# The weighted sum of an attention: its first column half as one 512-column product group in two later rounds

### Which function is being tuned?

```python
t = jnp.einsum('pc,bcn->bpn', Wt, xf)      # b = 1, p = 128, n = 1024
p = jnp.einsum('pc,bcn->bpn', Wp, xf)
g = jnp.einsum('pc,bcn->bpn', Wg, xf)
att = jax.nn.softmax(jnp.einsum('bpn,bpm->bnm', t, p), axis=-1)
y = jnp.einsum('bnm,bpm->bpn', att, g)     # the weighted sum
z = jnp.einsum('cp,bpn->bcn', Wz, y).reshape(b, C, h, w)
```

### What was edited?

The first two quarters become one half of 512 columns with the index q = 0, made in the fifth and the sixth round with 12 products in each; the third quarter (now q = 1) stays in the seventh and eighth round, the fourth (now q = 2) behind the rounds. The half lies in one bank (6) as before.

```diff
-        WSUM = (6, 6, 7, 0)
+        WSUM = (6, 7, 0)
...
-                    i = nc.vector.tensor_copy(y2[:, c], ps[:, WSUM[n + 1], qs(n - 1)])
+                    i = nc.vector.tensor_copy(y2[:, c], ps[:, WSUM[n], qs(n - 1)])
...
             def weighted(q, first, last):
+                cols, tiles = (hs(0), HT) if q == 0 else (qs(q + 1), HT + 2 * q)
                 if first == 0:
-                    pe.wait_ge(eth_ready, 4 * (q + 1))
+                    pe.wait_ge(eth_ready, 2 * tiles)
                     if q == 0:
                         pe.wait_ge(g2h_ready, 1)
-                    if q == 2:
+                    if q == 1:
                         pe.wait_ge(rb_ready, 1)
                 for s in range(first, last):
                     n, j = divmod(s, NT)
                     gpart, epart = ((g2_h, et_h), (g2_h, et_l), (g2_l, et_h))[n]
                     if s == NT:
-                        pe.wait_ge(etl_ready, 4 * (q + 1))
+                        pe.wait_ge(etl_ready, 2 * tiles)
                     if q == 0 and s == 2 * NT:
                         pe.wait_ge(g2l_ready, 1)
-                    i = mm(ps[:, WSUM[q], qs(q % 2)], gpart[:, j, :], epart[:, j, qs(q)], start=(s == 0), stop=(s == W_PRODUCTS - 1),
+                    at = cols.start % HALF
+                    i = mm(ps[:, WSUM[q], at:at + cols.stop - cols.start], gpart[:, j, :], epart[:, j, cols], start=(s == 0), stop=(s == W_PRODUCTS - 1),
                            skip_group_check=True)
-                if last == W_PRODUCTS and q > 0:
+                if last == W_PRODUCTS:
                     i.then_inc(y2_done, 1)
...
-                if i >= 2:
-                    q, part = divmod(i - 2, 2)
+                if i >= HT:
+                    q, part = divmod(i - HT, 2)
                     weighted(q, part * W_PRODUCTS // 2, (part + 1) * W_PRODUCTS // 2)
                 if i == HT:
                     row_sums()
             pe.wait_ge(wz2_in, 16)
-            weighted(3, 0, NT)
+            weighted(2, 0, NT)
             layer2_first()
-            weighted(3, NT, W_PRODUCTS)
+            weighted(2, NT, W_PRODUCTS)
```

### What does the profiler show before the change?

How to read it: one execution, slowest core, us unless ns; L and a number is a source line. 1 busy time by engine, 2 the same in 40 slices (tenths; PEclk the granted TensorE clock), 3 DMA queues, 4 the chain that set the end, 5 groups by cost and what they waited for, 6 DMA issues and landing times.

```text
span 89.9 us, 1344 instructions
## 1 busy us (share of the span) xinstructions
PE 81.8 (91%) x452; PEld 62.9 (70%) x452; DVE 65.7 (73%) x155; ACT 51.8 (58%) x97; POOL 32.1 (36%) x48
## 2 busy tenths in 40 slices
PE   3989999999999989999999999999998999999400
PEld 1323857687488868889899999999847888488200
DVE  5767983994695883997477588856899979694930
ACT  4253260994358579996985869700037537796620
POOL 6912356697208006804787725000040000002240
PEclk9999999999999999999999999999999999999985
DMA  2899000000000000000000000000000000000183
GB/s 36 323 396 322 0 0 0 0 0 0 0 4 7 0 0 0 0 0 0 7 4 0 0 0 0 0 7 0 0 0 0 0 0 0 0 0 0 58 299 113
DMA packets 2278, 3.54 MB, mean 39 GB/s; under 512 B 224, under 2 KB 1760, under 8 KB 2272
## 3 DMA queue, kind: packets, MB, share of 16 engines
q1 hardware_dynamic: 2128, 3.31, 10.3%
q10 hardware_dynamic: 144, 0.16, 0.7%
HBM read 2.42 MB, written 1.05 MB: 39 GB/s over the span
## 4 chain that ended last, share of the span: by engine, by line
PE 77%; DVE 8%; DMA 5%; ACT 3%; issue 1%; POOL 1%; ACTq 0%; DVEq 0%
PE ps L1127 13%; PE ps L1206 10%; PE ps L1109 8%; PE ps L1094 7%; PE ps L950 6%; DMA pa<-in_pack_a 5%; PE ps L1086 4%; PE ps L993 3%; PE ps L994 3%; PE ps L999 3%; PE ps L1252 2%; PE ps L983 2%; PE ps L939 2%; PE ps L1041 2%; DVE bn_st L795 2%; PE ps L930 2%
## 5 line engine op out<-in xcount | busy, mean ns | idle before, releaser
L746 DVE TENSOR_REDUCE nmx<-ps 128x1 f32<-128x1024 f32 x8 | 9.8, 1223 | 5.5 <-PE ps L1094 5.4
L524 ACT CAST et_h<-ps 128x512 fp32r<-128x512 f32 x16 | 8.6, 590 | 3.4 <-PE ps L1109 2.9
L630 DVE TENSOR_TENSOR et_l<-ps,et_h 128x512 fp32r<-128x512 f32 x16 | 10.2, 683 | 0.4 <-ACT et_h L524 0.4
L518 ACT ACTIVATE ex<-ps,nmx 128x1024 f32<-128x1024 f32 x8 | 9.1, 1133 | 1.7 <-DVE nmx L746 1.7
L930 PE MATMUL ps<-warm 128*128 128x512 bf16 x24 | 7.8, 467 | 1.4 <-POOL warm L342 1.4
L1109 PE MATMUL ps<-ident,ex 128*128 128x128 f32 x64 | 8.4, 274 | 0.0
L1109 PEld LDWEIGHTS ps<-ident,ex 128*128 128x128 f32 x64 | 7.3, 141 | 1.0 <-issue 0.2
L422 POOL TENSOR_TENSOR v<-x_sb,z 128x512 f32<-128x512 f32 x4 | 5.2, 1308 | 5.1 <-ACT x_sb L530 5.0
L1086 PE MATMUL ps<-p_h,t_h 128*128 128x512 f32 x16 | 6.6, 414 | 0.3 <-ACT ex L518 0.3
L1094 PE MATMUL ps<-p_l,t_h 128*128 128x512 f32 x16 | 6.3, 393 | 0.0
L1094 PE MATMUL ps<-p_h,t_l 128*128 128x512 f32 x16 | 6.3, 391 | 0.0
(11 more groups left out here) (204 smaller groups left out, 207.2 us busy)
## 6 DMA issues: line engine op xcount, KB each, us to landing
x_sb<-in_x SPq DMA_DIRECT2D x2, 512.0 KB, 4.4
out<-z SPq DMA_DIRECT2D x4, 128.0 KB, 2.0
out<-z SPq DMA_DIRECT2D x2, 256.0 KB, 2.5
w2t_sb<-in_w2t SPq DMA_DIRECT2D x1, 384.0 KB, 5.5
w3t_sb<-in_w3t SPq DMA_DIRECT2D x1, 384.0 KB, 5.8
pb<-in_pack_b SPq DMA_DIRECT2D x1, 164.0 KB, 4.9
pa<-in_pack_a ACTq DMA_DIRECT2D x1, 152.0 KB, 4.2
wz_sb<-in_wz2t SPq DMA_DIRECT2D x1, 128.0 KB, 5.3
```

What stands on the lines that cost most here:

```text
L518: nc.scalar.activation(ex[:, i % 2, :], pair(SCORE[i]), ACT.Exp, bias=nmx[:, i:i + 1], accum_out=rsum[:, i:i + 1]).then_inc(ex_done, 1)
L524: nc.scalar.copy(et_h[:, b * HT:(b + 1) * HT, ms(i)], bank(TRANS + b).rearrange("p (j n) -> p j n", j=HT)).then_inc(eth_ready, 1)
L630: return nc.vector.tensor_tensor(dst, src, as32(high), ALU.subtract)
L746: nc.vector.tensor_reduce(nmx[:, i:i + 1], pair(SCORE[i]), axis=AX.X, op=ALU.max, negate=True).then_inc(mx_done, 1)
```

### How long did it take before?

| | before |
|---|---|
| time, median of 3 runs (lowest to highest) | 92.08 us (91.71 to 92.48) |
| profiled execution: its time; span in the trace | 91.88 us; 89.9 us |
| TensorE matmul busy (PE) | 81.8 us, 91% of the span |
| VectorE busy (DVE) | 65.7 us, 73% |
| ScalarE busy (ACT) | 51.8 us, 58% |
| GpSimd busy (POOL) | 32.1 us, 36% |
| chain that ended last | PE 77%, DVE 8%, DMA 5%, ACT 3% |
| granted TensorE clock, mean | 0.983 |

### Faster or slower?

Run time went up by 1.7%.

The kernel became slower: 94.06 us (median of 6 runs, 93.16 to 95.41) against 92.12 us for the kernel before (6 runs, 91.71 to 92.66). The ratio is 1.0174, 95% interval 1.0108 to 1.0241, which is 1.0 to 2.2 us. One disturbed run of 95.41 us counts in the median and is left out of the ratio. The profiled execution took 94.4 us with a span of 92.4 us.

What follows compares the result with a forecast made beforehand. The prediction took TensorE's work and idle time to bound the rounds; 0.95 us and 0.2 us of waits less 0.2 us saved add about 0.95 us, so 92.08 becomes 93.0 us, range 92.3 to 93.6.

Steps and rivals of the forecast that it cites:

- The direction and the first stop: Slower by over 1%: chance 0.49; TensorE stands from 40.76 to about 41.7 us, before round four's gain product, some 0.95 us.
- The second stop: Round five: TensorE's six scores end near 45.8 us and it waits about 0.2 us for the scaled tile, ready near 45.95.
- No room to regain it: From round five TensorE is loaded fully, with longer rounds five and six, and no gap to regain the lost time.
- The saving by the width: The first half's products: four blocks of 1.43 us (5.72) become 24 wide products of 0.23 (5.52), saving 0.2 us.
- the sum is 0.95 + 0.2 - 0.2: Wait for ScalarE's copy, plus wait for the scaled tile, minus the width's saving: about 0.95 us more, passed to the end.
- only 0.5 us ahead of before: After the wait for the copy, TensorE keeps only 0.5 us of lead from the 1.43 us block that left round three.

### Why the prediction missed on size

The main cause of the slowdown is that 24 products left rounds three and four, where they had covered two waits of TensorE: for ScalarE's copy of the gain bank, and for the scaled tile five that VectorE and GpSimd make. Uncovered, the two stops cost 0.93 + 0.21 us of idle time and 0.27 + 0.22 us of restarts, the time that the first work behind a stop adds beyond what it adds in an unbroken stream. The products themselves cost the same again in rounds five and six, less 0.13 us for their width; the sum is 1.50 us, which is what the stretch of the eight rounds and the rest of the attention grew by in the trace (34.52 to 36.02 us). When the second gain product was given a second bank and GpSimd's scaling was put ahead of its second addition, this stretch fell to 34.77 us and the time to 92.40 (against 91.94 for the kernel before), with the products left where the change put them.

Point by point:

- *The direction and the first stop.* The prediction said that TensorE would stand from the first to the second gain product for some 0.95 us. The trace shows 0.93 us, ended by ScalarE's copy, as forecast.
- *The second stop.* Forecast was about 0.2 us of waiting for the scaled tile in round five; the trace shows 0.21 us, ended by GpSimd. Both sides of this wait came later than forecast: counted as in the kernel before, the six scores ended near 46.06 instead of 45.8 and the scaled tile near 46.23 instead of 45.95. Both stand behind the first stop, so the restart that the forecast left out (below) moved them together and the difference held.
- *No room to regain it.* From round five on TensorE was expected to be loaded without a gap; no new wait of it is listed there, and the 1.50 us pass on to the first product of L3. (The scores that open the stretch are those of the third tile; the prediction called them the second's, on which nothing hangs.)
- *The saving by the width.* Forecast 0.2 us, measured 0.13. The forecast took 0.23 us for a wide product, but twelve take 2.80 us, 0.233 each, and over 24 products this is 0.08 us. With the place of the change and the narrow products the stretch was 36.14 us, 0.12 longer than with the wide ones. "TensorE: Matmul & The Clock Gate" of the Trainium skill (section "Back-to-back issue gap") gives a fixed 2.5 ns on top of the columns for each isolated product, so that one wide product saves that little over two narrow ones. The products here stand in a stream; the trace agrees that the saving is small, with 239 ns for two narrow ones against 233 for a wide one, 6 ns a pair, and the measurement decides on its size.
- *The step that failed: "the sum is 0.95 + 0.2 - 0.2".* It counted a stop as its idle time alone. The prediction then had TensorE "only 0.5 us ahead of before" and at its full pace at once; the trace has it 0.23 us ahead when the scores of round four start. For the product behind the first stop added 0.50 us to the chain, where one in an unbroken stream adds 0.23, and the eight transposes behind the second added 1.09 instead of 0.87. These 0.49 us of restart, and the 0.07 by which the saving was too large, make the difference between 0.95 and 1.50 us. The list of waits does not hold the restarts: they stand in the busy time, which grew by 0.36 us with 0.13 us less work. The kernel before had shown it too, where its score products resumed behind a wait for ScalarE at 33.38 us with one of 0.50 us.
- *The range.* 92.3 to 93.6 us was centred 0.55 us too low for this reason. The measured 94.06 us lies above even the corrected sum of 92.12 + 1.50 = 93.6; the six runs spread from 93.16 to 95.41, and the interval of the ratio, 1.0 to 2.2 us, holds the 1.50. The profiled run of 94.4 us lost 0.60 us ahead of the stretch, in the first convolution, and 0.4 us behind it, in the stores. With narrow products in the same place the stretch was 1.62 us longer and the time 1.54 us (93.48 against 91.94), so the rest beyond the stretch is likely chance; that is argued and not shown.

The same page of the Trainium skill (section "Step-by-step: what each phase is for") says why a stream runs faster than its single products would: the drain of one overlaps the fill of the next, and an isolated product can't hide its own. By that rule a stop costs more than its idle time, and the trace agrees: 0.50 us on the chain behind the stop, 0.23 in the stream. Of the 0.27 us, 0.17 are the lost overlap with the products ahead: in the kernel before, the same product began that much before they had ended. The other 0.10 us are a longer run of the product itself. The load of its weights waited for the same copy (1.24 us) and started together with it; that this makes the 0.10 us was not tested. With added products in the stop, which nothing reads, the gain product still started at the copy and ended 0.50 us later, and the stretch stayed at 36.00 us: keeping TensorE busy does not take the restart away.

### What carries over to other kernels?

When work is moved on the engine that bounds the kernel, look at what it covered: in the kernel before, no wait showed at the place, because 1.43 us of products lay over a wait of 0.93 us for a copy that the next product needed. Find such covered waits by asking, for the instruction behind the block, when each of its inputs was ready, and price a stop as its idle time plus what the first work behind it adds beyond its pace in a stream, read from a stop that the trace already has. Where the move is wanted for another reason, free the wait first: here a second bank and an earlier scaling brought back 1.25 of the 1.50 us.

### What did the runs show of the hardware?

- A stop of TensorE cost more than its idle time: +0.27 us for a 512-column product behind 0.93 us of idling, +0.22 us for eight transposes behind 0.21 us. Most of this is overlap with the work ahead that is lost (0.17 and 0.16 us). The granted clock stayed at 1.00 over the stretch, so this is no loss of clock.
- The surcharge was the same at two lengths of the stop: eight transposes added 1.09 us to the chain behind 0.21 us of idling, and 1.09 us behind 0.59 us, with the second bank for the gain.
- Products that filled the stop (1.09 us of them) took nothing off it: the product that waited for the copy started at 42.28 us and took 0.50 us, against 42.29 and 0.50 with TensorE idle until then.
- Twelve 512-column products took 2.80 us and 24 of 256 columns 2.88 us, both at a granted clock of 1.00: the width is worth 3%.
